# Keys and first queries copied inside SBUF, the score bound ahead of the late splits, and five unread matmuls before attention

## The chip, the cores and the metric

One core of a Trainium2 chip runs one program: TensorE (PE) multiplies, VectorE (DVE) and ScalarE (ACT) compute on rows, GpSimd (POOL) sets a few constants, SyncE (SP) issues nearly all DMAs, which run on 16 DMA engines. SBUF has 128 partitions; PSUM has 8 banks, `PS[:, n, :]`. The metric is the device time of one launch in microseconds.

## The reference

A macaron layer on x of shape (1, 2048, 128), all float32: half an FFN, attention, half an FFN.

```python
x = x + 0.5 * ffn(layernorm(x))     # 128 -> 512, butterfly, + bias, gelu, butterfly, 512 -> 128
x = x + attn(layernorm(x))
x = x + 0.5 * ffn(layernorm(x))

# attn: 16 heads of 8, S = 2048
q = (x @ q_w) * sigmoid(unity_scale); k = x @ k_w; v = x @ v_w
scores = q k^T / sqrt(8)
allowed = (j % 4 == 0) | (|i - j| <= 8)
out = softmax(where(allowed, scores, -inf)) v @ o_w + o_b
```

## The kernel before

**Folding and blocks.** The butterfly matrices are multiplied into `UPW` and `DNW` once. The first FFN and the projections then run over four blocks of 512 rows (`NB = 4`, `QB = 512`). For block b TensorE issues, in this order: `ffn_up(b)`, `transpose_block(b + 1)`, `turn_rows(b - 1)`, `norm_sums(b - 2)`, `ffn_down(b)`, `qkv(b - 1)`; after the loop `norm_sums(3)` and one transpose of the norms (L510 to L530). Every engine has its own program order, and semaphores tie them; nothing is reordered.

**Parts.** A float32 q or k is split into three bf16 parts, and scores are products of all nine pairs of parts, in one matmul of 72 rows: row `(i * 3 + j) * 8 + d` of `QS` holds part i of q's dimension d, the same row of `KS` and `KL` part j of k's. Three rows more carry ones and the negative maximum, 75 in all. `KS` has the strided keys (every fourth), `KL` the local keys, `QS` the queries.

**The split (L936 to L946).** For a block, q (512 columns), strided keys (128) and local keys (384) stand in `QK[b % 2]`, 128 partitions with dimension and head on them. `split_cols` makes the three parts by four VectorE operations into `QKP[b % 2]`, a tile of 3 x 1024 bf16 for each partition; two blocks share a half of `PRO`. `split_block(b)` does all 1024 columns; for the last block `split_last(0)`, `(1)`, `(2)` do strided keys, local keys and queries. The last semaphore step of each releases SP.

**The way into the slots.** Partitions have to be rearranged (128 by dimension and head, into 8 by dimension with the heads along the row, and each part several times). Before, this goes through DRAM: `write_strided`, `write_q`, `write_local` (L283 to L295) write the parts to `ks_st`, `q_st`, `kl_st`; `load_strided` (72 partitions of 4 KB for a block), `load_q` (72 partitions for each of four head groups) and `load_k` (three loads of 24 partitions for each group) read them back. SP issues all of these in the order of its program, waits included, and the transfers of its queue are taken up in that order. `load_max` and `load_ones` fill rows 72 to 74.

**The bound.** Without a maximum subtracted, exponentials are safe if norms are small. `squares` (ScalarE) and `norm_sums` (TensorE) give squared norms of q and k, `norms(b)` (VectorE, L968) their maximum for a block; TensorE transposes the 64 maxima (L530), VectorE makes `FLAG` (L991 to L997), and PE, DVE and SP each load it and branch: 0 runs an exact maximum pass, 1, as with these inputs, jumps over it. `norm_sums(b)` waits for `norms(b - 1)`, as both use PSUM bank 7. Then attention runs in four iterations of 512 queries by four head groups; a group has eight score steps of two matmuls over the strided keys (steps 2c and 2c + 1 use the keys of block c, and in the first group wait for `ld_ks[c]`), and one step of local keys; ScalarE exponentiates each step, `values` follow. In the first group ScalarE's sixth step waits until all splits are done, since it writes where `QK` stands.

Of the kernel before, what the change touches and what calls it, by code (L numbers as in the profile page):

```python
# [14 lines left out]
P = 128  # L15
# [42 lines left out]
def program(nc, x, q_w, k_w, v_w, o_w, o_b, unity, w_exp_t, b_exp, up_near, up_far, up_b, dn_w, w_con, b_con, dn_b,  # L58
# [5 lines left out]
    with ctx:  # L64
# [8 lines left out]
        ks_st = nc.dram_tensor("k_strided_parts", [NCH, PARTS, PARTS, P, P], BF16, kind="Internal").ap()  # L73
# [43 lines left out]
        QKP = [PRO[:, o:o + 3 * QB].bitcast(BF16).rearrange("p (i s) -> p i s", i=PARTS) for o in (0, 3 * QB)]  # L117
# [79 lines left out]
        ks_out = [sem(f"ks_out{b}") for b in range(NB)]  # L197
# [52 lines left out]

        block = ctx.enter_context(nc.Block())
# [3 lines left out]
        def _(sp):  # L255
# [26 lines left out]
            def write_strided(b):  # L282
                sp.wait_ge(split, 4 * b + 4)  # L283
                for i in range(PARTS):
                    sp.dma_start(ks_st[b, i].rearrange("j p k -> p j k"), QKP[b % 2][:, :, SOF:LOF]).then_inc(ks_out[b], 16)

            def write_local(b):
                sp.wait_ge(split, 4 * b + 4 if b < NB - 1 else 4 * b + 8)
                sp.dma_start(kl_st[:, :, PADK + 3 * P * b:PADK + 3 * P * (b + 1)].rearrange("j p k -> p j k"),
                             QKP[b % 2][:, :, LOF:2 * QB]).then_inc(kl_out[b], 16)  # L290

            def write_q(b):
                sp.wait_ge(split, 4 * b + 4 if b < NB - 1 else 4 * b + 12)
                for j in range(PARTS):
                    sp.dma_start(q_st[b, :, j].rearrange("i p s -> p i s"), QKP[b % 2][:, :, 0:QB]).then_inc(q_out[b], 16)  # L295
# [25 lines left out]
            write_strided(0)  # L321
            write_q(0)
# [4 lines left out]
            load_strided(0)  # L327
            write_strided(1)
            write_local(1)
            sp.wait_ge(q_out[0], 16 * PARTS)  # L330
            for g in range(NG):
                load_q(0, g, ld_q[g])
            load_strided(1)
            for c in range(2):
                sp.wait_ge(kl_out[c], 16)
            for g in range(NG // 2):
                load_k(0, g, ld_q[g])
            write_q(1)
            write_strided(2)
            write_strided(NB - 1)  # L340
            load_strided(2)
            load_strided(NB - 1)
            for g in range(NG // 2, NG):
                load_k(0, g, ld_q[g])
# [849 lines left out]
```

## Time and profile before

| | us |
|---|---|
| median of 3 runs | 295.02 |
| the three runs | 289.57, 295.02, 295.31 |
| profiled execution | 288.89 |
| its span, first to last instruction | 287.1 |
| busy: PE, ACT, DVE | 250.6, 197.6, 128.0 |
| mean granted TensorE clock | 0.976 of full speed |

The span has three parts: folding and the first FFN with the projections (to 82 us), attention (from 88 to 254), the second FFN. All DMAs of the stretch in question are on SP's queue. Rows are read so: a start time and a duration in us, the engine, the line of the program, the operation with out<-in by tile names, and how many instructions are merged (x4). TensorE runs a float32 matmul as two instructions. `prologue_or_parts` is the tile with the split parts, `probs_all` the arena that holds `QK` and later the probabilities. A granted clock of 1.00 is 2.4 GHz, 0.50 is 1.2 GHz.

### The profile page before, as it was taken

Reading aid. Unit: us, or ns where it says so; the run is one execution under the profiler, and the core shown is the slowest. Engines: PE = TensorE matmul, PEld = TensorE weight load, DVE = VectorE, ACT = ScalarE, POOL = GpSimd, SP = SyncE. Lnnn points to the kernel's source line nnn. Section 1 sums busy time; section 2 is a strip of 40 time slices with the busy share of each in tenths; the row PEclk is TensorE's granted clock in tenths of the full one; section 3 lists DMA queues with packets and bytes.
Section 4 is the critical chain, followed back from the end, with each engine's and each line's share of the span. In section 5 each row is a group of like instructions: output and inputs, shape, how many; then the busy total and the mean of one; then the engine's idle time right before and its main releaser. Section 6 shows DMA issues by size and latency. Waiting matters only on the chain.

```text
span 287.1 us, 6935 instructions
## 1 busy us (share of the span) xinstructions
PE 250.6 (87%) x2913; PEld 136.9 (48%) x2913; DVE 128.0 (45%) x418; ACT 197.6 (69%) x254; POOL 7.3 (3%) x12
## 2 busy tenths in 40 slices
PE   2597879988816999989999989999899999889985
PEld 0474574746502344434544445444345444476654
DVE  4976649696970013322532334254225322445310
ACT  1744338483645799988799987999887999634430
POOL 9100000000000000000000000000000000000000
PEclk9999999999785999999999999999999999999999
DMA  6930000456987932123023302221330000001111
GB/s 221 228 99 2 0 0 1 145 158 166 224 226 208 340 88 64 23 72 81 17 66 80 80 13 68 80 62 23 77 80 0 2 3 2 2 0 37 40 37 37
DMA packets 26977, 22.63 MB, mean 79 GB/s; under 512 B 7831, under 2 KB 25175, under 8 KB 26923
## 3 DMA queue, kind: packets, MB, share of 16 engines
q1 hardware_dynamic: 25830, 21.80, 28.1%
q8 instruction: 25, 0.41, 0.6%
q10 hardware_dynamic: 1112, 0.34, 0.5%
q14 instruction: 10, 0.08, 0.1%
HBM read 13.98 MB, written 8.35 MB: 78 GB/s over the span
## 4 chain that ended last, share of the span: by engine, by line
PE 77%; DVE 12%; issue 4%; ACT 4%; DMA 1%; DVEq 0%; ACTq 0%
PE ps L586 22%; PE ps L608 22%; PE ps L470 10%; PE ps L429 7%; PE ps L618 3%; PE ps L593 3%; PE ps L443 2%; DVE xnorm L849 2%; PE ps L638 2%; ACT probs_all L795 1%; PE ps L626 1%; PE ps L455 1%; DVE stats L823 1%; PE ps L416 1%; DMA resid<-L_attn_x 1%
## 5 line engine op out<-in xcount | busy, mean ns | idle before, releaser
L791 ACT ACTIVATE probs_all<-ps 128x1024 f32<-128x1024 f32 x128 | 123.1, 1022 | 21.2 <-PE ps L586 20.6
L586 PE MATMUL ps<-q_slots,k_strided 75*128 75x512 bf16 x256 | 67.9, 389 | 9.0 <-issue 6.4
L608 PE MATMUL ps<-probs_all,v_strided 128*32 128x256 f32 x1024 | 69.0, 388 | 0.0
L586 PEld LDWEIGHTS ps<-q_slots,k_strided 75*128 75x128 bf16 x256 | 21.4, 99 | 45.0 <-issue 19.2
L608 PEld LDWEIGHTS ps<-probs_all,v_strided 128*32 128x32 f32 x1024 | 27.3, 110 | 32.2 <-issue 11.7
L1043 DVE RECIPROCAL rden<-ps 128x16 f32<-128x16 f32 x16 | 4.1, 258 | 71.1 <-PE ps L626 71.1
L702 ACT ACTIVATE gelu_h<-ps,bias_up 128x512 f32<-128x512 f32 x32 | 21.9, 687 | 19.7 <-PE ps L429 19.7
L470 PE MATMUL ps<-down_folded,gelu_h 128*128 128x128 f32 x256 | 30.5, 277 | 2.3 <-ACT gelu_h L702 2.3
L470 PEld LDWEIGHTS ps<-down_folded,gelu_h 128*128 128x128 f32 x256 | 29.2, 192 | 4.9 <-ACT gelu_h L702 2.8
L429 PE MATMUL ps<-xnorm_t,up_folded 128*128 128x512 f32 x64 | 29.3, 600 | 1.7 <-ACT xnorm_t L693 1.0
L1069 DVE SCALAR_TENSOR_TENSOR probs_all<-probs_all,mask_k_sb 128x1024 f32<-128x1024 f32 x16 | 19.6, 1224 | 14.5 <-ACT probs_all L795 14.0
L795 ACT ACTIVATE probs_all<-ps 128x1024 f32<-128x1024 f32 x16 | 16.4, 1024 | 3.7 <-PE ps L593 2.1
L934 DVE SCALAR_TENSOR_TENSOR resid<-ps,resid 128x512 f32<-128x512 f32 x8 | 5.5, 692 | 30.0 <-PE ps L470 30.0
L429 PEld LDWEIGHTS ps<-xnorm_t,up_folded 128*128 128x128 f32 x64 | 11.5, 190 | 14.8 <-issue 10.9
L1040 DVE COPY o_sb<-ps 128x256 f32<-128x256 f32 x16 | 6.8, 424 | 16.5 <-PE ps L618 15.2
L849 DVE TENSOR_SCALAR xnorm<-resid,mean_var,rstd 128x128 f32<-128x128 f32 x44 | 12.1, 342 | 0.2
L593 PEld LDWEIGHTS ps<-q_slots,k_local 75*64 75x64 bf16 x512 | 9.3, 112 | 5.9 <-ACT probs_all L791 5.4
L618 PEld LDWEIGHTS ps<-probs_all,v_local 128*32 128x32 f32 x512 | 7.9, 109 | 7.9 <-issue 5.9
L823 DVE BATCH_NORM_STATS2 stats<-resid 128x6 f32<-128x128 f32 x48 | 10.2, 280 | 2.9 <-DMA resid<-L_attn_x 2.7
L618 PE MATMUL ps<-probs_all,v_local 128*32 128x64 f32 x512 | 10.5, 222 | 1.0 <-DVE probs_all L1069 1.0
L693 ACT ACTIVATE xnorm_t<-ps 128x512 f32<-128x512 f32 x8 | 4.8, 594 | 9.4 <-PE ps L416 9.3
L593 PE MATMUL ps<-q_slots,k_local 75*64 75x64 bf16 x512 | 11.1, 197 | 0.0
(100 smaller groups left out, 202.0 us busy)
## 6 DMA issues: line engine op xcount, KB each, us to landing
q_parts<-prologue_or_parts SPq DMA_DIRECT2D x12, 384.0 KB, 5.1
q_slots<-q_parts SPq DMA_DIRECT2D x16, 288.0 KB
k_local<-k_local_parts SPq DMA_DIRECT2D x48, 78.0 KB
k_strided_parts<-prologue_or_parts SPq DMA_DIRECT2D x12, 96.0 KB, 2.8
k_local_parts<-prologue_or_parts SPq DMA_DIRECT2D x4, 288.0 KB, 5.0
k_strided<-k_strided_parts SPq DMA_DIRECT2D x4, 288.0 KB
out<-resid SPq DMA_DIRECT2D x4, 256.0 KB, 2.3
resid<-L_attn_x SPq DMA_DIRECT2D x1, 768.0 KB, 10.3
```

What stands on the lines that cost most here:

```text
L429: pe.matmul(PS[:, 1 + c, :], UPW[:, c * P:(c + 1) * P], XT[:, :], start=True, stop=True).then_inc(h_ps, 1)
L470: mm = pe.matmul(PS[:, 5, t * P:(t + 1) * P], GH[:, c, t * P:(t + 1) * P], DNW[:, c, :], start=(c == 0), stop=(c == NC - 1))
L586: mm = pe.matmul(PS[:, b0 + i, :], KS[:, ch, G * g + h, :], QS[:, g, h, :], start=True, stop=True)
L593: mm = pe.matmul(PS[r * W:(r + 1) * W, b0 + h // 2, (h % 2 * TB + t) * W:(h % 2 * TB + t + 1) * W], KL[:, g, h, w * WSTEP:w * WSTEP + W], ...
L608: mm = pe.matmul(PS[VC * h:VC * (h + 1), 6 + n % 2, 0:QB // 2], VS[:, ch, at:at + VC], probs, start=(ch == 0 and r == 0), stop=False, skip ...
L618: mm = pe.matmul(PS[VC * h:VC * (h + 1), 6 + n % 2, t * W:(t + 1) * W], VL[:, TB * it + t, at:at + VC], PL[:, h, t, :], start=False, stop= ...
L702: act.activation(GH[:, c, :], PS[:, 1 + c, :], ACT.Gelu, bias=BUP[:, c:c + 1]).then_inc(g_ready, 1)
L791: act.activation(PE_[:, ch // 2, 2 * m:2 * m + 2, ch % 2, :], PS[:, b0:b0 + 2, :], ACT.Exp).then_inc(p_ready, 1)
L795: act.activation(PL[:, :, :, :].rearrange("p h t q -> p (h t q)"), PS[:, b0:b0 + 2, :].rearrange("p a b -> p (a b)"), ACT.Exp).then_inc(p_ ...
L823: ln_link(dve.bn_stats(STAT[:, t, :], X[:, t, :]))
L849: ins = dve.tensor_scalar(xn[:, t, :], X[:, i, :], MV[:, i, 0:1], RS[:, i:i + 1], ALU.subtract, ALU.mult)
L1069: dve.scalar_tensor_tensor(pl, pl, 3.0e38, band, ALU.min, ALU.mult).then_inc(pl_ready, 1)
```

## The change

1. `load_strided(b)` no longer goes through DRAM: nine copies, one for each (i, j), take the strided part j straight from the 128 partitions of `QKP[b]` into the 8 partitions of `KS` from row `(i * 3 + j) * 8`. `ks_st` is gone. `load_q_first` does the same with block 0's queries, nine copies of 128 KB, for all head groups; blocks 1 to 3 keep the way through DRAM. If the exact pass is taken, `q_st[0]` is written from `QS` there.
2. `QKP` has four entries: blocks 0 and 2 share the first half of `PRO`, block 1 has the second, block 3 a new tile `LASTP`.
3. The splits of blocks 2 and 3 are cut in thirds, in the order `last_splits`. Ahead of the bound stand only the strided keys of both; the other four thirds follow after `FLAG`. The first of them, (2, 0), waits for all of block 0's copies and its local write.
4. The flag's operations read less: 16 numbers instead of 64, one operand straight from PSUM.
5. `keep_clock` issues matmuls whose result nobody reads: two before `turn_rows(3)`, one before the transpose of the maxima, two behind it.

```diff
-        QKP = [PRO[:, o:o + 3 * QB].bitcast(BF16).rearrange("p (i s) -> p i s", i=PARTS) for o in (0, 3 * QB)]
+        LASTP = sb("last_parts", [P, 3 * QB])
+        QKP = [t[:, o:o + 3 * QB].bitcast(BF16).rearrange("p (i s) -> p i s", i=PARTS) for t, o in ((PRO, 0), (PRO, 3 * QB), (PRO, 0), (LASTP, 0))]
...
+        last_splits = [(NB - 2, 0), (NB - 1, 0), (NB - 2, 1), (NB - 2, 2), (NB - 1, 1), (NB - 1, 2)]
...
-            def write_strided(b):
-                sp.wait_ge(split, 4 * b + 4)
+            def load_strided(b):
+                sp.wait_ge(split, split_seen(b, 0))
                 for i in range(PARTS):
-                    sp.dma_start(ks_st[b, i].rearrange("j p k -> p j k"), QKP[b % 2][:, :, SOF:LOF]).then_inc(ks_out[b], 16)
+                    for j in range(PARTS):
+                        r = (i * PARTS + j) * D
+                        sp.dma_start(KS[r:r + D, b, :, :], QKP[b][:, j, SOF:LOF]).then_inc(ld_ks[b], 16)
+
+            def load_q_first():
+                sp.wait_ge(split, 4)
+                for i in range(PARTS):
+                    for j in range(PARTS):
+                        r = (i * PARTS + j) * D
+                        sp.dma_start(QS[r:r + D, :, :, :].rearrange("d g h s -> d (g h) s"),
+                                     QKP[0][:, i, 0:QB]).then_inc(ld_q0, 16)
...
-            def load_strided(b):
-                sp.wait_ge(ks_out[b], 16 * PARTS)
-                sp.dma_start(KS[0:PROD, b, :, :].rearrange("r h k -> r (h k)"),
-                             ks_st[b].rearrange("i j (d h) k -> (i j d) (h k)", h=NH)).then_inc(ld_ks[b], 16)
...
+            def keep_clock(bank, n):
+
+                for _ in range(n):
+                    pe.matmul(PS[:, bank, :], UPW[:, 0:P], XT[:, :], start=True, stop=True)
+
             for b in range(NB + 1):
...
+                if b == NB:
+                    keep_clock(0, 2)
                 if b:
                     turn_rows(b - 1)
...
             norm_sums(NB - 1)
+            keep_clock(5, 1)
             pe.wait_ge(nm_step, NB + 1)
             pe.transpose(PS[0:1, 7, 0:64], NX[:, :], ID[0:64, 0:64]).then_inc(bt_ps, 1)
-
+            keep_clock(5, 2)
...
-            def split_last(part):
-
-                b = NB - 1
-                out, n = ((ks_out, 16 * PARTS), (kl_out, 16), (q_out, 16 * PARTS))[part]
+            def split_part(b, part):
+
+                if (b, part) == last_splits[0]:
+                    dve.wait_ge(ld_ks[0], 16 * PARTS * PARTS)
+                    dve.wait_ge(ld_q0, 16 * PARTS * PARTS)
+                    dve.wait_ge(kl_out[0], 16)
                 dve.wait_ge(qk_ready, 3 * b + 1 + part)
-                dve.wait_ge(out[b - 2], n)
...
+                if b == NB - 1:
+                    split_part(NB - 2, 0)
                 if b >= 2:
                     norms(b - 2)
-                if b:
+                if b and b < NB - 1:
                     split_block(b - 1)
-            split_last(0)
             norms(NB - 2)
-            split_last(1)
+            split_part(NB - 1, 0)
             norms(NB - 1)
...
-            split_last(2)
+            for b, part in last_splits[2:]:
+                split_part(b, part)
```

How this moves SP's program, from the first split on. Before, up to the local keys of the last groups:

```order
L285 DMA k_strided_parts<-prologue_or_parts 128x3x128 x3
L295 DMA q_parts<-prologue_or_parts 128x3x512 x3
L289 DMA k_local_parts<-prologue_or_parts 128x3x384
```

and, behind the eight loads of `load_max` and `load_ones`:

```order
L299 DMA k_strided<-k_strided_parts 72x2048
L285 DMA k_strided_parts<-prologue_or_parts 128x3x128 x3
L289 DMA k_local_parts<-prologue_or_parts 128x3x384
L305 DMA q_slots<-q_parts 72x2048 x4
L299 DMA k_strided<-k_strided_parts 72x2048
L310 DMA k_local<-k_local_parts 24x4x416 x6
```

In the change the same two places of SP's program read (the eight loads between the third row and the fourth are left out):

```order
L292 DMA k_strided<-prologue_or_parts 8x16x128 x9
L299 DMA q_slots<-prologue_or_parts 8x16x512 x9
L304 DMA k_local_parts<-prologue_or_parts 128x3x384
```

```order
L292 DMA k_strided<-prologue_or_parts 8x16x128 x9
L304 DMA k_local_parts<-prologue_or_parts 128x3x384
L320 DMA k_local<-k_local_parts 24x4x416 x12
L292 DMA k_strided<-prologue_or_parts 8x16x128 x9
L292 DMA k_strided<-last_parts 8x16x128 x9
```

Each of the nine copies writes 8 partitions; the keys of blocks 2 and 3 now stand behind all twelve `k_local` loads.

VectorE, from the normalised rows of block 3 to the flag; before:

```order
L849 TENSOR_SCALAR xnorm<-resid,mean_var,rstd 128x128 x4
L968 TENSOR_REDUCE norms<-ps 64x1
L940 CAST prologue_or_parts<-probs_all 128x1024
L942 TENSOR_TENSOR probs_all<-probs_all,prologue_or_parts 128x1024
L944 CAST prologue_or_parts<-probs_all 128x1024
L946 TENSOR_TENSOR prologue_or_parts<-probs_all,prologue_or_parts 128x1024
L940 CAST prologue_or_parts<-probs_all 128x128
```

and in the change:

```order
L863 TENSOR_SCALAR xnorm<-resid,mean_var,rstd 128x128 x4
L954 CAST prologue_or_parts<-probs_all 128x128
L956 TENSOR_TENSOR probs_all<-probs_all,prologue_or_parts 128x128
L958 CAST prologue_or_parts<-probs_all 128x128
L960 TENSOR_TENSOR prologue_or_parts<-probs_all,prologue_or_parts 128x128
L979 TENSOR_REDUCE norms<-ps 64x1 x2
L954 CAST last_parts<-probs_all 128x128
```

The split of 1024 columns has left this place; one of 128 columns now stands ahead of `norms(1)`, and its CAST carries the wait for block 0's copies.

## Rows read from the trace of the kernel before

**Rows 1.** The page, part 4: chain that ended last, by engine

```profile
PE 77%; DVE 12%; issue 4%; ACT 4%; DMA 1%; DVEq 0%; ACTq 0%
```

**Rows 2.** Chain in order of time, 71.5 to 90: start us, us, what

```profile
73.00 0.59 DVE norms L968
73.59 0.61 DVE prologue_or_parts L940
...
77.35 0.23 DVE prologue_or_parts L940
...
78.40 0.68 DVE norms L968
79.08 0.28 DVE prologue_or_parts L940
...
80.93 0.60 DVE norms L968
...
81.76 0.23 PE ps L530
...
82.80 5.61 issue
```

**Rows 3.** Timeline of PE, 60 to 99: start us, us, instructions [idle before]

```profile
59.78 1.88 PE L429 MATMUL ps<-xnorm_t,up_folded 128*128 128x512 f32 x4
...
67.38 0.39 PE L489 MATMUL ps<-xnorm_t_strided,k_w_sb 128*128 128x128 f32 x2
...
69.11 0.38 PE L496 MATMUL ps<-v_w_sb,xnorm_t_strided 128*128 128x128 f32 x2
...
73.05 0.66 PE L480 MATMUL ps<-ident_sb,xnorm 128*128 128x128 f32 x4 [2.54 <-DVE xnorm L849]
73.73 0.61 PE L509 MATMUL ps<-squares,head_sel_sb 128*32 128x512 bf16 x2
74.27 0.80 PE L489 MATMUL ps<-xnorm_t_strided,k_w_sb 128*128 128x128 f32 x2
...
77.52 0.39 PE L496 MATMUL ps<-v_w_sb,xnorm_t_strided 128*128 128x128 f32 x2
...
79.55 0.39 PE L509 MATMUL ps<-squares,head_sel_sb 128*32 128x512 bf16 x2 [0.40 <-ACT squares L708]
...
88.41 3.57 PE L586 MATMUL ps<-q_slots,k_strided 75*128 75x512 bf16 x8 [6.43 <-issue]
91.91 1.93 PE L608 MATMUL ps<-probs_all,v_strided 128*32 128x256 f32 x16
93.78 1.25 PE L586 MATMUL ps<-q_slots,k_strided 75*128 75x512 bf16 x4
...
95.96 1.04 PE L586 MATMUL ps<-q_slots,k_strided 75*128 75x512 bf16 x4
```

**Rows 4.** Timeline of SP's queue: start us, us, DMA issues

```profile
70.65 2.54 SPq L310 DMA_DIRECT2D k_local<-k_local_parts  x6
```

**Rows 5.** Windows: stretch, us, busy per engine, PEclk, DMA share, GB/s

```profile
53.25:53.50 0.25, 0.25 (x5) 0.25 (x4) 0.00 (x0) 0.00 (x0) 0.00 (x0) 1.00 0.39 92
56.00:59.00 3.00, 3.00 (x23) 1.80 (x22) 2.62 (x18) 2.21 (x6) 0.00 (x0) 1.00 1.01 340
60.00:61.00 1.00, 1.00 (x3) 0.38 (x2) 1.00 (x3) 0.98 (x3) 0.00 (x0) 1.00 0.16 26
71.00:73.00 2.00, 0.00 (x0) 0.00 (x0) 1.82 (x10) 1.95 (x3) 0.00 (x0) 1.00 0.76 229
114.00:115.00 1.00, 1.00 (x8) 0.31 (x4) 0.00 (x0) 0.97 (x2) 0.00 (x0) 1.00 0.76 139
123.40:124.60 1.20, 1.20 (x15) 0.45 (x16) 0.00 (x0) 1.17 (x2) 0.00 (x0) 1.00 0.78 172
```

**Rows 6.** The same view, for the TensorE clock

```profile
74.00:77.00 3.00, 3.00 (x8) 1.60 (x7) 2.90 (x4) 1.66 (x5) 0.00 (x0) 0.50 1.04 270
88.00:94.00 6.00, 5.59 (x25) 1.73 (x26) 0.00 (x0) 3.77 (x4) 0.00 (x0) 0.50 0.89 245
```

More of the change, by code:

```diff
@@ L196, in program @@
         split = sem("split")
-        ks_out = [sem(f"ks_out{b}") for b in range(NB)]
+        ld_q0 = sem("ld_q_first")
         kl_out = [sem(f"kl_out{b}") for b in range(NB)]
@@ L248, in pairs_of, with split_seen @@
             return range(max(0, TB * b - 1), TB * b + TB - (b < NB - 1))
+        last_splits = [(NB - 2, 0), (NB - 1, 0), (NB - 2, 1), (NB - 2, 2), (NB - 1, 1), (NB - 1, 2)]
+        def split_seen(b, part):
+            return 4 * b + 4 if b < NB - 2 else 4 * (NB - 2) + 4 * last_splits.index((b, part)) + 4
         block = ctx.enter_context(nc.Block())
@@ L280, in _ @@
             sp.wait_ge(pads_out, 16 * 4)
-            def write_strided(b):
-                sp.wait_ge(split, 4 * b + 4)
+            def load_strided(b):
+                sp.wait_ge(split, split_seen(b, 0))
                 for i in range(PARTS):
-                    sp.dma_start(ks_st[b, i].rearrange("j p k -> p j k"), QKP[b % 2][:, :, SOF:LOF]).then_inc(ks_out[b], 16)
+                    for j in range(PARTS):
[8 more added lines that the diff above has]
+                                     QKP[0][:, i, 0:QB]).then_inc(ld_q0, 16)
             def write_local(b):
-                sp.wait_ge(split, 4 * b + 4 if b < NB - 1 else 4 * b + 8)
+                sp.wait_ge(split, split_seen(b, 1))
                 sp.dma_start(kl_st[:, :, PADK + 3 * P * b:PADK + 3 * P * (b + 1)].rearrange("j p k -> p j k"),
-                             QKP[b % 2][:, :, LOF:2 * QB]).then_inc(kl_out[b], 16)
+                             QKP[b][:, :, LOF:2 * QB]).then_inc(kl_out[b], 16)
             def write_q(b):
-                sp.wait_ge(split, 4 * b + 4 if b < NB - 1 else 4 * b + 12)
+                sp.wait_ge(split, split_seen(b, 2))
                 for j in range(PARTS):
-                    sp.dma_start(q_st[b, :, j].rearrange("i p s -> p i s"), QKP[b % 2][:, :, 0:QB]).then_inc(q_out[b], 16)
-            def load_strided(b):
-                sp.wait_ge(ks_out[b], 16 * PARTS)
-                sp.dma_start(KS[0:PROD, b, :, :].rearrange("r h k -> r (h k)"),
-                             ks_st[b].rearrange("i j (d h) k -> (i j d) (h k)", h=NH)).then_inc(ld_ks[b], 16)
+                    sp.dma_start(q_st[b, :, j].rearrange("i p s -> p i s"), QKP[b][:, :, 0:QB]).then_inc(q_out[b], 16)
             def load_q(it, g, done):
@@ L326, in _ @@
                 load_ones(0, g)
-            load_strided(0)
-            write_strided(1)
+            load_strided(1)
             write_local(1)
[L330 to L333, printed above, removed]
             for c in range(2):
                 sp.wait_ge(kl_out[c], 16)
-            for g in range(NG // 2):
+            for g in range(NG):
                 load_k(0, g, ld_q[g])
-            write_q(1)
-            write_strided(2)
-            write_strided(NB - 1)
             load_strided(2)
             load_strided(NB - 1)
-            for g in range(NG // 2, NG):
-                load_k(0, g, ld_q[g])
+            write_q(1)
             write_local(2)
@@ L353, in _ @@
                 for g in range(NG):
-                    sp.wait_ge(ld_q[g], 16 * SLOT_LOADS)
+                    sp.wait_ge(ld_q[g], 16 * (SLOT_LOADS - 1))
+                sp.wait_ge(ld_q0, 16 * PARTS * PARTS)
+                sp.dma_start(q_st[0].rearrange("i j (d h) s -> (i j d) h s", h=NH), QS[0:PROD, :, :, :].rearrange("r g h s -> r (g h) s")).then_inc(q_out[0], 16)
+                sp.wait_ge(q_out[0], 16)
                 for b in range(NB):
                     sp.wait_ge(kl_out[b], 16)
-                for b in range(NB):
+                for b in range(1, NB):
                     sp.wait_ge(q_out[b], 16 * PARTS)
@@ L375, in _ @@
                 sp.wait_ge(kl_out[b], 16)
-            for b in range(NB):
+            for b in range(1, NB):
                 sp.wait_ge(q_out[b], 16 * PARTS)
@@ L537, in _ @@
                 for b in range(NB):
[L538 removed]
+                    pe.wait_ge(ld_ks[b], 16 * PARTS * PARTS)
                 for it in range(NB):
@@ L644, in _ @@
                     before = (it, g - 1) if g else (it - 1, NG - 1) if it else None
-                    pe.wait_ge(ld_q[g], 16 * SLOT_LOADS * (it + 1))
+                    pe.wait_ge(ld_q[g], 16 * (SLOT_LOADS * (it + 1) - 1))
+                    if it == 0 and g == 0:
+                        pe.wait_ge(ld_q0, 16 * PARTS * PARTS)
                     for s in range(NSTEP):
                         if it == 0 and g == 0 and s < 8 and s % 2 == 0:
-                            pe.wait_ge(ld_ks[s // 2], 16)
+                            pe.wait_ge(ld_ks[s // 2], 16 * PARTS * PARTS)
                         scores(it, g, s)
@@ L788, in _ @@
                             if u == 0 and s == 5:
-                                act.wait_ge(split, 4 * NB + 8)
+                                act.wait_ge(split, split_seen(NB - 1, 2))
                                 act.wait_ge(sq_done, NB)
```

18 lines of the change are left out of this document (6 added, 12 removed).

## The prediction

> **What bounds the kernel now.** I began with the page's chain by engine [rows 1]: TensorE has 77% of it, VectorE 12%, "issue" 4%. The attention blocks and both FFNs are TensorE and ScalarE work that the change leaves alone, so I went to the one place that it touches, from the last FFN block of the first half to the first scores. The chain in order of time [rows 2] shows what ends last there: VectorE makes the normalised rows of block 3 (to 73.0), then `norms(1)`, the whole split of block 2 (73.59 to 77.35), a third of the split of block 3, `norms(2)`, a second third (79.08 to 80.93), `norms(3)`, one transpose, four tiny operations to 82.80, and then 5.61 us of "issue" up to the first score at 88.41. The reader should see two things: VectorE's splits stand ahead of the bound, and from the flag to the first score 5.6 us pass in which no engine row has work for TensorE. The inputs of group 0 are not what that gap waits for: the slot loads were issued by 73.2 [rows 4].
>
> TensorE [rows 3] waits 2.54 us for block 3's rows at 73.05, runs `norm_sums(2)` at 73.73 and `qkv(3)` from 74.27, half of it at a granted clock of 0.50 [rows 6], and `norm_sums(3)` until 79.94.
>
> **The change, intended side.** VectorE loses 3.76 us (split of block 2) and 1.85 us (second third of block 3) ahead of the bound, and gains the key third of block 2, 1.05 us (the same four operations on 128 columns, 77.35 to 78.40 [rows 2]). That third now stands ahead of `norms(1)`, and TensorE's `norm_sums(2)` waits for `norms(1)`, with `qkv(3)` queued behind it. If nothing else waits, `norms(1)` ends at 73.0 + 1.05 + 0.6 = 74.65, `norm_sums(2)` takes 0.54 (73.73 to 74.27 [rows 3]), and `qkv(3)` starts at 75.2, 0.9 later than now. At full clock the q product is done 1.73 later, as in block 2 (67.38 to 69.11): 76.9. From there to `norm_sums(3)` ScalarE copies q and squares it, 2.0 us (77.52 to 79.55): 78.9. Then `norm_sums(3)` 0.4, `norms(3)` and the maximum 0.8 (80.93 to 81.76 [rows 2]), the transpose 0.25, four tiny operations 0.8: flag at 81.2 for 82.80. That is a gain of 1.6 us. If the five filler matmuls also keep the clock, the stretch from 88 to 94 at 0.50 [rows 6] gives back at most 2.3 us: eight score matmuls take 3.57 there and would take 2.1 at the later pace (1.04 for four), sixteen value matmuls 1.93, and half of it at double pace.
>
> **The change, the copies.** The wait that decides is new: before the key third of block 2, VectorE waits until all nine key copies, all nine query copies and the local write of block 0 have landed, since the tile is reused. VectorE gets there at 73.0. Before, nothing on VectorE waited there. So what do eighteen copies into 8 partitions each cost? No such copy is in the trace. The nearest rows are transfers by number of destination partitions [rows 5]:
>
> - writes from 128 partitions to DRAM: 340 GB/s, DMA share 1.01 (all 16 engines);
> - loads into 72 partitions: 229 GB/s, share 0.76 (about 12 engines);
> - loads into 24 partitions, at 114 and at 123 us: 139 and 172 GB/s, share 0.76 and 0.78, so the same 12 engines, but slower;
> - loads into 3 partitions: 26 GB/s, share 0.16 (under 3 engines; how fast they were issued may bind here too).
>
> With the same engines busy, the rate falls with the number of destination partitions: 3.2 GB/s for each partition at 72, 5.8 to 7.2 at 24, 8.7 at 3. Eight partitions then take 8 x 5.8 = 46 to 8 x 7.2 = 57 GB/s. The bound from the other side is the rate of one engine, 340/16 = 21 GB/s, times the eight engines that eight rows can keep busy, as three rows keep three: 170 GB/s. I take 52, since the 24-partition and the 3-partition rows lie on both sides of 8 and agree on rate per partition, while the 170 needs a rate per partition (21 GB/s) that no row reaches.
>
> Nine key copies are 288 KB (0.295 MB), 5.7 us at 52 GB/s; nine query copies 1152 KB (1.18 MB), 22.7 us. Block 0's first bytes flow at 53.4 [rows 5]. So 53.4 + 5.7 + 22.7 = 81.8, and the local write (0.295 MB at 340 GB/s) ends at about 82.8 (80.3 at 57 GB/s, 86.5 at 46). Before, the same q parts went out and came back in 2.3 MB of wide transfers that nothing early waited for.
>
> The Trainium skill, SBUF — State Buffer, section "Door 1: The DMA port swizzle", says that a transfer reaches only those of 16 ports, about 27 GB/s each, that its partitions lie on, in groups of four; eight aligned partitions are two ports. By it the estimate is 54 GB/s, 5.4 + 21.7 us, and the nine query copies land at 80.5; for 24 partitions (six ports, 163 GB/s) the trace's 139 and 172 agree.
>
> The sum then is:
>
> - VectorE starts the key third at 82.8 instead of taking up `norms(1)` at 73.0: it ends at 83.9, `norms(1)` at 84.5, `norm_sums(2)` on TensorE at 85.0, and `qkv(3)` starts there instead of 74.27;
> - TensorE is idle for over 8 us before it, so the two fillers at 70.5 don't save the clock; from the start of `qkv(3)` to the end of `norm_sums(3)` I take what stands there now, also half at 0.50: 79.94 - 74.27 = 5.7, so 90.7;
> - `norms(3)` and maximum 0.8 (one filler, 0.94, hides beside it), transpose 0.25, four tiny operations 0.8: flag at 92.6; plus 5.6 of issue: first score at 98.2, **+9.8 us**;
> - behind the query copies in the queue: eight loads of 3 partitions (4 x 21.8 KB at about 22 GB/s, 4 us, partly beside the next), the keys of block 1 (5.7), together 8 us, to 90.8; local write and landing 1.8; twelve `k_local` loads (0.94 MB at 155 GB/s) 6.0, to 98.6; keys of block 2 to 104.3 and of block 3 to 110.0. Group 0's own loads are in by about 95. The third pair of score steps comes 5.4 us after the first score (88.41 to 93.78 [rows 3]) and just meets its keys; the fourth comes 7.55 after it (95.96), at 105.8, and waits until 110.0: **+4.2 us**.
>
> Together +14 us on the profiled execution's 288.9 us (span 287.1, 1.8 around it): **303 us**. At 57 GB/s: first score at 95.8, block 3's keys at 104, +8, 297. At 46: first score at 102, keys at 117.5, +21, 310. The three timed runs before are 289.6, 295.0 and 295.3; the profiled execution belongs to the low one, the median lies 6 us above. A result can fall on either, so I put the forecast at 305. The late splits cost nothing: two of 1.85 us and two of about 2.25 (512 columns, between the 384 and 1024 of [rows 2]) end 8.2 us after the flag, and ScalarE comes to the step that waits for them, its sixth, no sooner than 5.6 + 5.4 us after it.
>
> **Rivals.**
> A. *The copies run at engine rate, and the change does what it says.* For it: no row shows a copy inside SBUF, and eight engines could carry 170 GB/s. Against it: the 24-partition rows. Query and key copies then take 1.18/170 = 6.9 and 0.295/170 = 1.7 us: landed at about 63, ten us ahead of VectorE. The time is 288.9 less 1.6 to 3.9, 285 to 287, with the median's offset up to 293. The point from which this decides: the 1.475 MB of narrow copies landed by 73.0 less 0.9 for the local write, in 18.7 us, which is 79 GB/s. Below it VectorE stalls microsecond for microsecond. The Trainium skill, same page, section "Summary: rules for kernel authors", gives 436 GB/s for SBUF to SBUF transfers; by that alone the query copies would take 2.7 us and this rival would be right.
> B. *Copies in time, but the first block loses what the bound gains.* The key third ahead of `norms(1)` costs TensorE 0.9, and the two fillers behind the transpose take 1.9 us at full clock (two of the same kind, 1.88 at 59.78 [rows 3]) or up to 3.7 at half, while the flag follows after 0.8: if the branch waits behind them it starts 1.1 to 2.9 us late. Sum -1.6 + 1.1 to 2.9: 288 to 290. No change.
> C. *The stall comes, but the keys are on time* (queue overlap better than I add up): +7 to +10, 296 to 299; it is the lower part of my range.
>
> **Numbers.** Forecast with C 0.74; A 0.16; B 0.10. The forecast's own range is 296 to 314 (310 plus part of the offset). To leave out no more than 2 in 10 I go down to 290, where B and A with the offset lie. Faster or slower means 2%, about what a measurement of this kernel can tell from no change: faster 0.06 (A would need 6 us, and finds 2 to 4), same 0.20, slower 0.74.
>
> **What would show it.** Right: VectorE idle from 73 to about 82, released by a DMA of q_slots or k_local_parts; DMA rate about 50 GB/s at a share near 0.5 from 54 to 81; `norm_sums(2)` after 84; the flag near 92; a TensorE wait inside the first group before the fourth pair of score steps; everything after the first group later by the same amount. Wrong: over 75 GB/s in that stretch and VectorE without idle time at 73; then A or B, told apart by whether the flag-to-score gap stays 5.6.

## The result, and the profile after

| | before | change |
|---|---|---|
| median, us | 290.49 (10 runs) | 297.69 (10 runs) |
| lowest to highest, us | 287.59 to 295.31 | 296.07 to 303.16 |
| ratio to before, 95% interval | | 1.027 (1.022 to 1.032) |
| profiled execution, its span, us | 288.89, 287.1 | 300.42, 298.6 |
| granted TensorE clock in it | 0.976 | 0.957 |

The change is slower by 2.7%, 7 to 8 us. The profiled executions lie 11.5 us apart. Both kernels vary between two levels of mean granted clock from run to run (before, mostly 287 to 291 us near 0.976 and 293 to 296 near 0.953; the change, 296 to 299 at 0.97 and 300 to 303 at 0.955 to 0.96), what decides between them stays open, the change's profiled execution has the lower one, and disturbed runs are left out of the ratios. What follows explains the 11.5 us between the two traces, and not the 7 to 8 one by one.

The page's chain by engine and by line, for the change; [rows 1] had 1% of DMA and nothing of SyncE's queue:

```profile
PE 69%; DVE 12%; DMA 7%; SPq 6%; ACT 4%; issue 2%; DVEq 0%
PE ps L620 20%; PE ps L598 20%; PE ps L474 8%; PE ps L433 6%; DMA k_local_parts<-prologue_or_parts 5%; SPq L292 3%; PE ps L630 3%; PE ps L605 3%; SPq L299 2%; PE ps L447 2%; PE ps L650 2%; DVE xnorm L863 1%; ACT probs_all L809 1%; DVE probs_all L956 1%; PE ps L638 1%
```

DMA and SPq together hold 13%. In order of time the chain shows where, and answers to [rows 2]:

```profile
64.22 15.33 DMA k_local_parts<-prologue_or_parts
...
79.74 0.24 DVE prologue_or_parts L954
...
80.89 0.60 DVE norms L979
...
81.62 0.61 PE ps L513 x2
82.24 0.73 PE ps L493 x2
...
87.66 0.39 PE ps L513 x2
...
89.87 0.14 DVE bounded L1009
...
103.26 2.50 DMA k_strided<-last_parts
```

The first row is the local write of block 0: issued at 64.22, landed at 79.55, 15.33 us for a transfer of 0.295 MB, because the nine query copies lie ahead of it. Behind it come the key third, `norms(1)`, `norm_sums(2)`, `qkv(3)` and the bound; the flag is there at 90.01. Near the end stands the second DMA, the keys of block 3. Between the last two rows the chain runs over VectorE's late splits (90.01 to 98.22) into these key copies. That link is not a wait: the copies need only block 3's key third, which is ready by 84.5, and SyncE issues them back to back with those of block 2 (its queue is shown below). VectorE's timeline:

```profile
70.96 1.11 DVE L863 TENSOR_SCALAR xnorm<-resid,mean_var,rstd 128x128 f32<-128x128 f32 x4
79.74 0.23 DVE L954 CAST prologue_or_parts<-probs_all 128x128 bf16<-128x128 f32 x1 [7.67 <-DMA k_local_parts<-prologue_or_parts]
```

TensorE's, the rows that answer to [rows 3]:

```profile
81.62 0.61 PE L513 MATMUL ps<-squares,head_sel_sb 128*32 128x512 bf16 x2 [8.84 <-DVE norms L979]
...
87.98 1.12 PE L520 MATMUL ps<-xnorm_t,up_folded 128*128 128x512 f32 x2
89.04 0.21 PE L542 MATMUL ps<-ident_sb,norms_max 64*1 64x64 f32 x1
89.18 1.98 PE L520 MATMUL ps<-xnorm_t,up_folded 128*128 128x512 f32 x4
95.03 2.92 PE L598 MATMUL ps<-q_slots,k_strided 75*128 75x512 bf16 x8 [3.87 <-issue]
97.88 1.93 PE L620 MATMUL ps<-probs_all,v_strided 128*32 128x256 f32 x16
99.75 1.89 PE L598 MATMUL ps<-q_slots,k_strided 75*128 75x512 bf16 x4
101.57 1.94 PE L620 MATMUL ps<-probs_all,v_strided 128*32 128x256 f32 x16
105.80 1.89 PE L598 MATMUL ps<-q_slots,k_strided 75*128 75x512 bf16 x4 [2.30 <-DMA k_strided<-last_parts]
...
110.10 1.04 PE L598 MATMUL ps<-q_slots,k_strided 75*128 75x512 bf16 x4
```

Two rows of the kernel before that [rows 3] leaves out:

```profile
94.96 1.07 PE L608 MATMUL ps<-probs_all,v_strided 128*32 128x256 f32 x16
...
98.56 1.04 PE L586 MATMUL ps<-q_slots,k_strided 75*128 75x512 bf16 x4
```

Read the loss off three landmarks. The first score comes at 95.03, before at 88.41: +6.6. The fourth pair of score steps comes at 105.80, before at 95.96: +9.8. Of the 3.2 us that were added between the two, 2.30 are the wait for block 3's keys and 0.9 is the clock: the third pair takes 1.89 (before 1.25) and the value matmuls behind it 1.94 (before 1.07), while the first eight scores are a little faster, 2.92 for 3.57. The first step of the next group stands at 110.10, before at 98.56: +11.5, which is the whole difference of the spans. Nothing is lost or gained behind it.

SyncE's queue (start, us, instructions), from the first split on:

```profile
51.57 6.01 SPq L292 DMA_DIRECT2D k_strided<-prologue_or_parts  x9
57.63 6.55 SPq L299 DMA_DIRECT2D q_slots<-prologue_or_parts  x9
64.22 0.51 SPq L304 DMA_DIRECT2D k_local_parts<-prologue_or_parts  x1
...
68.64 12.67 SPq L292 DMA_DIRECT2D k_strided<-prologue_or_parts  x9
...
84.41 4.93 SPq L320 DMA_DIRECT2D k_local<-k_local_parts  x12
89.38 8.23 SPq L292 DMA_DIRECT2D k_strided<-prologue_or_parts  x9
97.66 6.21 SPq L292 DMA_DIRECT2D k_strided<-last_parts  x9
```

Windows, the columns as in [rows 5]:

```profile
56.00:58.00 2.00, 2.00 (x19) 1.34 (x19) 1.69 (x13) 1.41 (x4) 0.00 (x0) 1.00 0.22 49
62.00:64.00 2.00, 1.54 (x12) 1.31 (x13) 1.93 (x4) 1.45 (x4) 0.00 (x0) 1.00 0.53 58
70.00:74.00 4.00, 2.17 (x8) 0.80 (x6) 1.90 (x9) 3.27 (x6) 0.00 (x0) 1.00 0.58 65
74.00:78.00 4.00, 0.00 (x0) 0.00 (x0) 0.00 (x0) 0.00 (x0) 0.00 (x0) 0.66 0.56 83
82.00:85.50 3.50, 3.50 (x8) 1.94 (x7) 1.72 (x5) 0.77 (x2) 0.00 (x0) 0.50 0.37 106
95.70:105.70 10.00, 7.80 (x42) 2.10 (x40) 2.41 (x5) 5.67 (x6) 0.00 (x0) 0.50 0.26 64
```

Two kinds of narrow copy read differently. The query copies (62 to 74) keep about half the engines busy, share 0.53 to 0.58, and move 58 to 65 GB/s, some 7 GB/s for each busy engine, where a full one moved 21 [rows 5]. The key copies (56 to 58) move 49 GB/s at a share of only 0.22: there the engines are idle most of the time, and SyncE's own issue time, 6.01 us for nine, 0.67 each, sets the pace (32.8 KB in 0.67 us is 49 GB/s). The last two rows show the clock at 0.50 after each idle stretch of TensorE: in the first it had fallen to 0.66 on the mean of 74 to 78, in the second TensorE had been idle from 91.16 to 95.03.

### The profile page after: what moved, and what is told of

Its sections match the earlier page's. It is cut to its first block, busy times and chain, and to the rows that moved or that the text cites. A ratio compares the mean times of both kernels' runs of the same rounds, so it can differ in the third digit from the quotient of the medians.

```text
span 298.6 us, 6982 instructions
## 1 busy us (share of the span) xinstructions
PE 257.3 (86%) x2923; PEld 138.0 (46%) x2923; DVE 129.3 (43%) x426; ACT 197.5 (66%) x254; POOL 7.3 (2%) x12
## 4 chain that ended last, share of the span: by engine, by line
PE 69%; DVE 12%; DMA 7%; SPq 6%; ACT 4%; issue 2%; DVEq 0%
PE ps L620 20%; PE ps L598 20%; PE ps L474 8%; PE ps L433 6%; DMA k_local_parts<-prologue_or_parts 5%; SPq L292 3%; PE ps L630 3%; PE ps L605 3%; SPq L299 2%; PE ps L447 2%; PE ps L650 2%; DVE xnorm L863 1%; ACT probs_all L809 1%; DVE probs_all L956 1%; PE ps L638 1%
## 5 line engine op out<-in xcount | busy, mean ns | idle before, releaser
L598 PE MATMUL ps<-q_slots,k_strided 75*128 75x512 bf16 x256 | 68.7, 393 | 8.7 <-issue 3.9
L620 PE MATMUL ps<-probs_all,v_strided 128*32 128x256 f32 x1024 | 70.7, 395 | 0.0
L809 ACT ACTIVATE probs_all<-ps 128x1024 f32<-128x1024 f32 x16 | 16.4, 1024 | 5.0 <-PE ps L605 3.5
L433 PEld LDWEIGHTS ps<-xnorm_t,up_folded 128*128 128x128 f32 x64 | 11.5, 190 | 14.8 <-issue 10.9
L737 ACT ACTIVATE probs_all<-ps 128x128 f32<-128x128 f32 x4 | 1.1, 278 | 20.6 <-PE ps L495 11.5
L513 PE MATMUL ps<-squares,head_sel_sb 128*32 128x512 bf16 x8 | 1.8, 442 | 11.7 <-DVE norms L979 8.8
```

Of the source, the lines that this page charges most:

```text
L433: pe.matmul(PS[:, 1 + c, :], UPW[:, c * P:(c + 1) * P], XT[:, :], start=True, stop=True).then_inc(h_ps, 1)
L598: mm = pe.matmul(PS[:, b0 + i, :], KS[:, ch, G * g + h, :], QS[:, g, h, :], start=True, stop=True)
L620: mm = pe.matmul(PS[VC * h:VC * (h + 1), 6 + n % 2, 0:QB // 2], VS[:, ch, at:at + VC], probs, start=(ch == 0 and r == 0), stop=False, skip ...
L809: act.activation(PL[:, :, :, :].rearrange("p h t q -> p (h t q)"), PS[:, b0:b0 + 2, :].rearrange("p a b -> p (a b)"), ACT.Exp).then_inc(p_ ...
```

## The experiments

Nine kernels, in three groups on one chip each. "Before" is the kernel before, run beside each group: median 292.65, 290.29 and 289.74 us. Line numbers shift by a few between kernels. Ratios are to those runs of the kernel before. Where kernels of different groups are compared by their medians, the text says so or gives the two traces.

**1. The first queries go through DRAM again, all else as in the change.**

```diff
-            load_q_first()
+            write_q(0)
...
+            sp.wait_ge(q_out[0], 16 * PARTS)
+            for g in range(NG):
+                load_q(0, g, ld_q[g])
...
-                    dve.wait_ge(ld_q0, 16 * PARTS * PARTS)
+                    dve.wait_ge(q_out[0], 16 * PARTS)
```

> The change with one part undone: block 0's queries go through DRAM again (three writes of 128 partitions, four loads of 72); the keys stay narrow copies inside SBUF, and VectorE waits for the queries' write instead of their copies. Theory (the nine narrow query copies, 59 to 78.5 us, hold up everything): block 0 has left its tile by about 66, VectorE does not wait at 73, the flag comes at 81 to 82 and the first score at 87; the keys of block 3 may still be 2 us late. Time 288 to 291, about that of the kernel before. Rival (the order of the splits or the fillers cost the time, not the query copies): it stays near 297.

Measured: 290.76 us, ratio 1.001 (0.993 to 1.008). One window, then TensorE:

```profile
60.00:64.00 4.00, 2.71 (x11) 1.35 (x10) 3.93 (x8) 3.80 (x7) 0.00 (x0) 1.00 1.00 332
```

```profile
75.22 0.39 PE L505 MATMUL ps<-squares,head_sel_sb 128*32 128x512 bf16 x2 [1.07 <-DVE norms L969]
...
89.86 3.57 PE L590 MATMUL ps<-q_slots,k_strided 75*128 75x512 bf16 x8 [6.95 <-issue]
```

The query parts leave at 332 GB/s, VectorE does not wait, and `norm_sums(2)` runs at 75.22, 6.4 us earlier than in the change. The whole loss is gone with this one edit. No gain stands in its place: the flag comes at 81.8 as expected, but 8.1 us pass from it to the first score, which was expected at 87 and comes at 89.86. Nothing waits for keys behind it.

**2. Block 2 splits into a tile of its own, so VectorE's wait goes and every copy stays.**

```diff
+        OWNP = sb("own_parts", [P, 3 * QB])
-... ((PRO, 0), (PRO, 3 * QB), (PRO, 0), (LASTP, 0))
+... ((PRO, 0), (PRO, 3 * QB), (OWNP, 0), (LASTP, 0))
...
-                if (b, part) == last_splits[0]:
-                    dve.wait_ge(ld_ks[0], 16 * PARTS * PARTS)
-                    dve.wait_ge(ld_q0, 16 * PARTS * PARTS)
-                    dve.wait_ge(kl_out[0], 16)
```

> The change with block 2's parts in a tile of their own, so that VectorE has nothing to wait for at 72; all copies stay. Theory (two clocks run beside each other: VectorE's stall and SP's queue of narrow copies; the second ends last): the stall of 7.7 us is gone and the flag comes at about 81, but group 0's local keys land at 87 and the keys of block 3 still only at 103 to 106, so the fourth pair of score steps starts there as now; time 294 to 298, at most 2 us better than the change. Rival (VectorE's stall alone is the loss): 288 to 290.

Measured: 301.22 us, ratio 1.036 (1.028 to 1.044).

```profile
91.01 3.59 PE L599 MATMUL ps<-q_slots,k_strided 75*128 75x512 bf16 x8 [8.80 <-DMA k_local<-k_local_parts]
...
101.42 1.89 PE L599 MATMUL ps<-q_slots,k_strided 75*128 75x512 bf16 x4 [4.96 <-DMA k_strided<-own_parts]
...
107.26 1.03 PE L599 MATMUL ps<-q_slots,k_strided 75*128 75x512 bf16 x2 [2.09 <-DMA k_strided<-last_parts]
```

The flag is there at 81.05, as the intended side of the change wants it, and the first score still waits until 91.01 for local keys, the third pair for block 2's keys, the fourth for block 3's. So the wait on VectorE alone is not the loss. Two things are late beside each other, VectorE's release and everything queued behind the query copies, and taking the first away uncovers the second. My number was 3 us too low, and I had expected at most a small gain: the median is 3.5 us above the change's, the profiled span 1.4 (300.0 for 298.6). SyncE begins the loads of local keys at 86.76 where the change has 84.41, and takes 6.32 us over them for 4.93; why is not shown.

**3. The five fillers go.**

```diff
-                if b == NB:
-                    keep_clock(0, 2)
...
-            keep_clock(5, 1)
...
-            keep_clock(5, 2)
```

> The change without its five unread matmuls. Theory: they hide in waits and keep the clock only for the first two steps of attention, where the matmuls then take 2.9 for 3.6 us; without them the time is the same within 1 us, 297 to 299. Rival (they stand in the way of the transpose or of the branch): 295 or less.

Measured: 301.0 us, ratio 1.036 (1.033 to 1.039), 3.3 us above the change's median, from four runs and another group; the profiled spans are 1.0 apart (299.6 and 298.6).

```profile
94.67 3.57 PE L594 MATMUL ps<-q_slots,k_strided 75*128 75x512 bf16 x8 [5.30 <-issue]
...
104.66 1.89 PE L594 MATMUL ps<-q_slots,k_strided 75*128 75x512 bf16 x4 [0.86 <-DMA k_strided<-last_parts]
```

```profile
92.70:113.00 20.30, 17.47 (x116) 5.60 (x116) 6.58 (x12) 10.55 (x11) 0.00 (x0) 0.50 0.58 176
```

The landmarks come no later than in the change, 94.67 and 104.66; what is lost lies behind them, where the clock stays at 0.50 until 113; in the change the step at 110.10 is already back at full pace. The profile's mean clock is 0.943; the change's is 0.957 in its profiled run and 0.97 in most others. The fillers are worth 1 us by the two traces and about 3 by the medians. I had expected no more than 1 us.

**4. The same copies into rows nine apart: row (i, j, d) moves from `(i * 3 + j) * 8 + d` to `9 * d + 3 * j + i`, everywhere.** Local and query parts in DRAM change their layout to match.

```diff
-                        r = (i * PARTS + j) * D
-                        sp.dma_start(QS[r:r + D, :, :, :].rearrange("d g h s -> d (g h) s"),
+                        r = j * PARTS + i
+                        sp.dma_start(QS[r:PROD:PARTS * PARTS, :, :, :].rearrange("d g h s -> d (g h) s"),
...
-                    sp.dma_start(KL[i * PARTS * D:(i + 1) * PARTS * D, g, :, :], keys).then_inc(done, 16)
+                    sp.dma_start(KL[i:PROD:PARTS, g, :, :], keys).then_inc(done, 16)
```

> The change with the rows of the product renumbered, row = 9 d + 3 j + i instead of 24 i + 8 j + d: each narrow copy still writes 8 partitions, but 9 apart instead of next to each other; the loads of 24 rows write every third row, DRAM layouts follow, and the local keys are written in three DMAs. Nothing else changes. Theory (eight neighbouring partitions share two ways into SBUF, which the query copies saturate at 61 GB/s): eight partitions 9 apart take 110 to 170 GB/s, the queries land by 67 to 70, VectorE does not wait; the key copies don't get faster, since SP issues one in 0.65 us. Time 288 to 291. Rival (eight engines or the issue on SP set the rate, wherever the rows are): queries still at about 60 GB/s, 296 to 299.

Measured: 301.08 us over four runs (297.0 to 301.75), too spread out for an interval. Windows, and TensorE:

```profile
54.00:56.00 2.00, 2.00 (x18) 1.89 (x17) 0.26 (x1) 0.00 (x0) 0.00 (x0) 1.00 0.21 46
...
62.00:64.00 2.00, 0.71 (x7) 0.40 (x5) 1.93 (x3) 1.83 (x5) 0.00 (x0) 1.00 0.53 167
...
66.00:70.00 4.00, 4.00 (x28) 3.13 (x26) 1.83 (x8) 0.77 (x3) 0.00 (x0) 1.00 0.52 147
```

```profile
97.60 1.89 PE L599 MATMUL ps<-q_slots,k_strided 75*128 75x512 bf16 x4 [4.70 <-DMA k_strided<-prologue_or_parts]
...
103.55 1.89 PE L599 MATMUL ps<-q_slots,k_strided 75*128 75x512 bf16 x4 [2.19 <-DMA k_strided<-last_parts]
```

This is the clean half of the answer: the same bytes, eight destination rows a copy as before and the same share, 0.52 to 0.53, but 147 to 167 GB/s in place of 58 to 65. The number of rows does not set the rate; their being neighbours does. The key copies stay at 46 GB/s and share 0.21, so neighbourhood is not their limit, issue is. The Trainium skill, SBUF — State Buffer, section "Door 1: The DMA port swizzle", has eight aligned neighbours on two ports, by its rate for a port an estimate of 54 GB/s; by its formula eight rows nine apart lie on eight ports. The trace agrees in kind, with 58 to 65 and up to 167 GB/s. The Trainium skill, DMA: Bandwidth & Descriptors, section "Why a DMA increments its semaphore by 16 and not by 1", gives a copy with 128 partitions on one side and 8 on the other eight engines; the share of 0.53 agrees.

The time was missed. VectorE no longer waits, the first score comes at 87.47, and then the keys of blocks 2 and 3 are late: the twelve `k_local` loads ahead of them take SyncE 10.01 us in this layout, 4.93 in the change.

**5. Kernel 4 with SyncE's order altered: the keys of blocks 2 and 3 go ahead of the local keys of groups 1 to 3.** Kernels 6 and 9 take the same edit.

```diff
-            for g in range(NG):
-                load_k(0, g, ld_q[g])
+            load_k(0, 0, ld_q[0])
             load_strided(2)
             load_strided(NB - 1)
+            for g in range(1, NG):
+                load_k(0, g, ld_q[g])
```

> The kernel with the product's rows 9 apart, and in SP's program the keys of blocks 2 and 3 right behind the local keys of group 0, ahead of those of groups 1 to 3. Theory (once the query copies are fast, the end is set by SP, which issues 12 loads of local keys and 18 key copies before the fourth pair of score steps may start): block 2's keys land at about 90, block 3's at about 96, the first group runs through from 87.5, and the time falls by 7 to 9 us against the same rows in the old order, to 288 to 292. Rival (SP's order hides; something else holds the first group): it stays at 297 to 301.

Measured: 291.65 us, ratio 1.007 (1.003 to 1.012). Kernel 4's four runs are too spread out to set a median against it; the profiled spans are 8.0 us apart (290.8 and 298.8). Of TensorE's two waits for keys one is left, and it is shorter:

```profile
97.65 1.89 PE L600 MATMUL ps<-q_slots,k_strided 75*128 75x512 bf16 x4 [1.63 <-DMA k_strided<-last_parts]
```

With the first bound gone and the second nearly so, most of the loss is back, as expected (288 to 292).

**6. Kernel 1 with that order.**

> Block 0's queries through DRAM, keys as narrow copies, and the keys of blocks 2 and 3 issued ahead of the local keys of groups 1 to 3. Theory: in the same kernel with the old order the first group did not wait for keys (steps ran through from 89.9), so the order gains nothing: 287 to 292, within 0.5% of it. Rival: 2 us better.

Measured: 287.1 us, ratio 0.991 (0.988 to 0.994).

```profile
86.77 3.57 PE L591 MATMUL ps<-q_slots,k_strided 75*128 75x512 bf16 x8 [3.78 <-issue]
...
94.04 1.04 PE L591 MATMUL ps<-q_slots,k_strided 75*128 75x512 bf16 x4
```

This is the best kernel of the study, a little under 1% faster than before. TensorE's order is that of kernel 1, and the keys did not bind there; what shrank is the gap between flag and first score, from 8.1 to 4.9 us. I had expected no difference; the profiled spans are 3.1 us apart (288.3 and 285.2), about as much as the gaps.

**7. Kernel 1 with the keys through DRAM too, as in the kernel before; the bound ahead of the late splits and the fillers stay.**

```diff
                 for i in range(PARTS):
-                    for j in range(PARTS):
-                        r = (i * PARTS + j) * D
-                        sp.dma_start(KS[r:r + D, b, :, :], QKP[b][:, j, SOF:LOF]).then_inc(ld_ks[b], 16)
...
+                sp.wait_ge(ks_out[b], 16 * PARTS)
+                sp.dma_start(KS[0:PROD, b, :, :].rearrange("r h k -> r (h k)"),
+                             ks_st[b].rearrange("i j (d h) k -> (i j d) (h k)", h=NH)).then_inc(ld_ks[b], 16)
```

> The change without any narrow copy: keys and queries of all blocks go through DRAM, as before; the late splits behind the bound, the tile for block 3, the smaller flag operations and the five unread matmuls stay. SP writes block 2's strided keys between the local keys of groups 0 and 1. Theory (all of the loss is in the narrow copies; the rest of the change is worth 1.6 us for the bound and holds the clock): flag at about 81, fast runs at 286 to 288, ratio to the kernel before 0.985 to 0.995. Rival (the reordering itself costs, as VectorE's key third now stands ahead of norms(1) and the fillers ahead of the branch): 289 to 292.

Measured: 290.35 us, ratio 0.998 (0.993 to 1.002). The rest of the change costs next to nothing and is worth at most 0.7%. I had expected a gain of 0.5 to 1.5%. Its profiled execution, 293.31 us and so above the median, has the flag at 81.7 as expected, but 6.0 us pass from there to the first score, and the scores and value matmuls run at the pace of the half clock until 105.

**8. The kernel before plus the fillers alone.**

```diff
+                if b == NB:
+                    keep_clock(0, 2)
                 if b:
                     turn_rows(b - 1)
...
+            keep_clock(5, 1)
...
+            keep_clock(5, 2)
```

> The kernel before with the five unread matmuls alone. Theory: they keep the granted clock at full through the projections of block 3 (now 0.50 from 74 to 77) and into the first scores; 1 to 3 us better than the kernel before, 286 to 290, and no run with a mean clock under 0.96. Rival (they only take room): same or slower, and clocks as before.

Measured: 288.72 us, ratio 0.997 (0.993 to 1.000).

```profile
82.18 3.78 PE L516 MATMUL ps<-xnorm_t,up_folded 128*128 128x512 f32 x4
87.71 3.57 PE L595 MATMUL ps<-q_slots,k_strided 75*128 75x512 bf16 x8 [1.75 <-issue]
```

Here `qkv(3)` runs at full clock, but `norms(2)` is late as before; the last two fillers run at half clock (3.78), and so do the first scores. The first score comes 0.7 earlier than before. The fillers alone win too little to tell from nothing by the ratio. The expectation on the clock held: its twelve runs have mean clocks of 0.965 to 0.988, where 16 of the 35 runs of the kernel before beside it lie under 0.96.

**9. The change with the order of kernel 5 and nothing else.**

> The change with SyncE's order alone altered: keys of blocks 2 and 3 ahead of the local keys of head groups 1 to 3; the narrow copies stay in neighbouring partitions. Theory (two bounds in a row: VectorE's wait to 79.7 sets the first score, and SP's order sets the fourth pair of score steps): VectorE still waits to about 79.7, flag at 90, first score at 95, and the fourth pair no longer waits for its keys, so it starts 7.5 after the first score (102.6) where the change has 105.8. That is 3.2 us, of which SP's remaining issue time may keep one: 294 to 296 where the change takes 297.7, about 2% over the kernel before. Rival (the copies' issue time on SP, 0.65 us each, is the second bound and not their order): the fourth pair starts at 105 as before, time unchanged, 297 to 298.

Measured: 295.88 us, ratio 1.021 (1.015 to 1.027), 1.8 us under the change.

```profile
103.89 1.04 PE L599 MATMUL ps<-q_slots,k_strided 75*128 75x512 bf16 x4
```

The fourth pair waits for nothing and starts at 103.89 (105.80 in the change), though the first score is 0.6 later here (95.66), as is everything in this trace from the first key copies on (52.17 for 51.57). VectorE's stall is still whole. So of the change's 7 to 8 us the queue's order holds about 2, and some 6 are left while the stall stands. The two medians are from different groups, and their intervals overlap; the trace carries this more than the medians do. The kernel with this order and without the stall, narrow query copies still there, was not run. Kernel 2 suggests that it would not win all of the 6: there the local keys of group 0, which stand ahead of the reordered keys, let the first score go only at 91.01.

## Why the prediction was right, and where its sizes were off

The mechanism was the forecast's: VectorE stands at block 2's key third until block 0's narrow copies have landed, TensorE's `norm_sums(2)` and `qkv(3)` stand behind it, and a second wait, for keys of block 3, follows in the first group. Kernels 1, 2 and 9 show both parts. Its steps against the trace:

| step | forecast | measured |
|---|---|---|
| VectorE reaches the wait | 73.0 | 72.1 |
| wait ends | 82.8 | 79.7 |
| `qkv(3)` starts | 85.0 | 82.2 |
| `norm_sums(3)` ends | 90.7 | 88.05 |
| flag | 92.6 | 90.0 |
| first score | 98.2 | 95.0 |
| fourth pair of score steps | 110.0 | 105.8 |

**The query copies, sized at 52 GB/s.** This is the mis-sized term that moved the time most. They moved 58 to 65; 1.18 MB at 61 is 19.3 us where the sum had 22.7. The wait ends 3.1 us sooner than forecast, and every row below it in the table carries that. The reasoning behind the value was also wrong in part: I read a rate for each destination partition off rows of 72, 24 and 3 partitions, and kernel 4 shows that the same eight rows take 147 to 167 GB/s once they lie apart. The bound of 170 that I set aside because no row reached it is about right for rows apart. For neighbours the value held by luck of the rows being neighbours too.

**The key copies, 5.7 us each block.** Right in size (6.01, 6.21), wrong in reason: SyncE's issue time sets it, 0.67 us a copy, and kernel 4 does not shorten it. And only blocks 0 and 3 are issued at that pace; block 2's nine copies took 8.23 us and block 1's, queued behind the query copies, 12.67.

**`qkv(3)` at half clock, 5.7 us to the end of `norm_sums(3)`.** Measured 5.8 (82.24 to 88.05), at 0.50 as the window from 82 shows. That the two early fillers don't save this stretch was right.

**Flag to first score, 5.6 us.** Measured 5.0. Without fillers (kernel 3) it is 4.5, which looks like rival B's late branch. But the kernel before with the fillers (kernel 8) has 4.65, less than the 5.6 without them, although its last two fillers run at half clock. So no trace shows that fillers hold up the branch; the last section has what the gap does follow.

**Keys of block 3 at 110.0, +4.2 us.** They landed at 105.8. The wait is there (2.30 us idle), and the fourth pair follows the first score after 10.8 us, 3.2 more than before. It starts 4.2 us sooner than forecast: 3.1 from the earlier release, the rest from the queue, which took 26.1 us from the wait's end to these keys where the sum had 27.2. That these two agree is luck, since the terms are off both ways: keys and local write of block 1 took 4.7 us to the first load of local keys (84.41) where the sum had 9.8, because SyncE had issued the keys by 81.31; the twelve loads took 4.9 for 6.0, block 2's keys 8.2 for 5.7, and block 3's, from 97.66 to 105.76, 8.1 for 5.7.

**The fillers, left out of the sum on the ground that they don't save the clock.** Right for `qkv(3)`, wrong for attention: kernel 3 puts them at 1 us between the traces and 3 between the medians, in the groups behind the landmarks, a place I did not look at. In the kernel before, alone, they bring little (kernel 8). The half clock inside attention was not priced at all: from the fourth pair to the next group's first step the change takes 4.3 us (105.80 to 110.10), the kernel before 2.6 (95.96 to 98.56), so 1.7 of the 11.5 are this.

**The offset of 2 us from the median shown.** It rested on a median of three runs, 295.02; the ten runs have 290.49. Without it the forecast is 303. The account of the miss is then: 2.5 us too much in the sum (14 for 11.5), 2 of offset, and 2.7 because the profiled execution of the change lies above its median. Together 7.2, and 305 less 297.7 is 7.3. Set against what was measured from median to median, 7.2 us, the 14 of the sum are twice the cost. The range was met near its lower end, where rival C has it.

**The late splits at nothing** and **the key third ahead of `norms(1)`, 1.05 us** held: the third took 1.15 us, the late splits end at 98.2, 8.2 after the flag, and ScalarE, at its sixth step only at about 102, waits for TensorE alone. The intended side was also right as far as it could be seen: with no wait the flag comes at 81.05 in kernel 2 and 81.8 in kernel 1, where the sum had 81.2.

**The rivals.** A needed the copies landed by 73. Kernel 4 reaches its rate, and even then the second bound takes the gain; with that removed too (kernel 5) the time is 0.7% above before, not 285 to 287. Its turning point was incomplete: it priced VectorE's wait and not the keys. C's time, 296 to 299, is the one measured, but its mechanism, keys on time, is not: kernel 9, where they are, is faster still.

## What to carry to other kernels

Before a copy inside SBUF replaces a way through DRAM, look at the partitions it writes: into a few neighbouring ones it runs at a sixth of the wide rate, and whatever shares its queue or waits for its source tile pays for that (58 to 65 GB/s here, against 332 to 340). Read two numbers together, the DMA share and the GB/s: half the engines busy at a low rate is a limit at the destination, a share of 0.2 with SyncE's queue full is issue time, and the two want different cures. When a stall is found, ask what stands second in line, and test by removing the first alone: here that gained nothing in kernels 2 and 4, and in kernel 4 it paid once the queue's order was changed as well.

## What the runs showed of the hardware that I had not expected

- SyncE's issue time does not follow the bytes. A copy of 8x16x128 and one of 8x16x512, four times as large, are both issued in 0.61 us, 0.66 apart; the nine large ones of the change took 6.55 us in all because one of them took 1.30, and 5.93 in kernel 4. A load of 24x4x416 takes 0.41 (4.93 for twelve), and 0.83 in kernel 4, where it writes every third row.
- Eight destination rows nine apart take 147 to 167 GB/s, eight neighbours 58 to 65, at the same share of engines.
- A wide write behind such copies is held up by the busy half of the engines. Of the 384 packets of block 0's local write half move at 65.3 to 66.3, beside the query copies (from 64 to 66 the share is 0.76 and the rate 119 GB/s), and the other half only at 76.1 to 78.7, when the copies run out.
- The gap from the flag to the first score, in which no engine row has work for TensorE, was 5.6 us before, 5.0 in the change, 8.1 in kernel 1 and 4.9 in kernel 6, whose TensorE program is that of kernel 1. The DMA view names queues by kind, and each of these gaps has a transfer of 16 KB on a queue of the kind "instruction". The stretch from 84 to 86 of the kernel before, then 86 to 88 of kernel 1:

```profile
q8 instruction: 1, 0.02, 5.4%
...
q8 instruction: 1, 0.02, 4.3%
```

| | flag | transfer | first score |
|---|---|---|---|
| before | 82.8 | 84.9 to 86.7 | 88.4 |
| change | 90.0 | 92.0 to 93.4 | 95.0 |
| kernel 1 | 81.8 | 86.8 to 88.2 | 89.9 |
| kernel 6 | 81.8 | 84.0 to 85.1 | 86.8 |

In every one of the eleven kernels but kernel 2, whose first score waits for keys, the first score follows 1.5 to 1.8 us behind the end of the last such transfer. What differs is the rest: the transfer begins 2.0 to 3.2 us after the flag, 5.0 in kernel 1, and takes 0.9 to 1.7. That TensorE waits there for instructions behind its branch is the reading that fits; the profile does not say whose instructions they are. What makes the transfer late in kernel 1 stays open. Traffic alone does not: the DMA share is 0.9 in kernel 1 from 84 to 86 and 0.94 in kernel 8 from 83 to 85, where the transfer begins 2.0 us after the flag.
